# GpSimd's second-half router bias moved behind a wait for VectorE's one-hot in step 7

### Which function is being tuned?

```python
x = x + conv_block(ln_c(x))                     # x: (16, 64, 112, 112)
t = tokens(x)                                   # (16, 12544, 64)
n = ln_t(t)
probs = softmax(n @ router_w + router_b)        # 8 experts
top_p, top_i = top_k(probs, 2); top_p /= sum(top_p)
out = t + sum_k top_p[k] * (n @ expert_w[top_i[k]] + expert_b[top_i[k]])
# conv_block(v) = v * sigmoid(conv3x3(stack(max_c(v), mean_c(v))) + conv_b)
```

### What was edited?

In rounds 2 to 7 GpSimd now waits, late in step 7, for VectorE's `oh1_0`; the wait stands ahead of its units of that place. In every round with a C stage (2 to 8) the addition of the second half's bias moves from ahead of that wait to behind it. Round 1, which has no such units, keeps its order. No arithmetic changes.

```diff
@@ -325,7 +325,7 @@
             if r <= PAIRS and place in ROOT_END:
                 b_done(eng, r, B_DVE, ROOT_END[place])
-            if r == PAIRS and place in HALF_END:
+            if place in HALF_END and (r == PAIRS or place == 15) and r <= PAIRS:
                 b_done(eng, r, B_DVE, HALF_END[place])
@@ -1371,8 +1371,6 @@
                 elif step == 6:
                     logits_scaled(r, 1)
-                elif step == 7:
-                    logits_biased(r, 1)
                 elif step == 9:
@@ -1382,6 +1380,11 @@
+            def router_late(r, step):
+
+                if step == 7:
+                    logits_biased(r, 1)
+
@@ -1395,6 +1398,7 @@
             def early_body(r):
                 for step in range(STEPS):
                     router(r, step)
+                    router_late(r, step)
                     if step == 1:
                         to_pool(r)
@@ -1413,6 +1417,8 @@
                         vector_place(pool, r, 2 * step + 1)
                     if tail:
                         router_tail(r - 1, step)
+                    if Bp:
+                        router_late(r, step)
                     if ahead:
                         scale_unit(r, v + 1, 0)
                         scale_x(r, v + 1)
```

### What did one profiled run look like?

How to read it: one execution, slowest core, us unless ns; L and a number is a source line. 1 busy time by engine, 2 the same in 40 slices (tenths; PEclk the granted TensorE clock), 3 DMA queues, 4 the chain that set the end, 5 groups by cost and what they waited for, 6 DMA issues and landing times.

```text
span 1414.0 us, 33097 instructions
## 1 busy us (share of the span) xinstructions
PE 1310.5 (93%) x11750; PEld 620.3 (44%) x11750; DVE 1267.5 (90%) x1527; ACT 1052.3 (74%) x3950; POOL 1055.1 (75%) x643
## 2 busy tenths in 40 slices
PE   8865989999899998999899998999989998999998
PEld 8864434444344443444344443444434333333332
DVE  6787899989999899998989899998999988998887
ACT  5678878888799897988888887998879644444442
POOL 6335686778678786777958777787867779787985
PEclk9955999999999999999999999999999999999999
DMA  6442556767567675576666666676756556656774
GB/s 223 131 139 58 167 172 197 211 189 213 171 184 222 187 212 177 171 234 193 188 194 198 197 202 184 190 211 195 205 171 187 158 163 169 186 161 186 206 207 145
DMA packets 85845, 259.97 MB, mean 184 GB/s; under 512 B 13744, under 2 KB 13744, under 8 KB 85680
## 3 DMA queue, kind: packets, MB, share of 16 engines
q1 hardware_dynamic: 85680, 257.85, 61.3%
HBM read 206.42 MB, written 51.38 MB: 182 GB/s over the span
## 4 chain that ended last, share of the span: by engine, by line
PE 67%; DVE 14%; issue 8%; ACT 2%; POOL 0%; DVEq 0%; ACTq 0%; POOLq 0%
PE moe L571 40%; PE tm L496 10%; PE gb L517 9%; DVE gx L717 8%; PE tm L556 2%; PE tm L510 2%; PE moe L565 2%; PE tm L595 1%; DVE stats L694 1%; DVE ge L739 1%; DVE u L842 1%; DVE ot L730 1%; ACT sq L1004 1%; DVE oh L764 1%; DVE early_s L694 1%
## 5 line engine op out<-in xcount | busy, mean ns | idle before, releaser
L571 PE MATMUL moe<-gx,wc 128*64 128x448 f32 x3584 | 814.1, 558 | 0.0
L717 DVE TENSOR_TENSOR gx<-gb,xd 128x896 f32<-128x896 f32 x672 | 710.4, 1085 | 80.1 <-PE gb L517 73.3
L1249 POOL TENSOR_TENSOR gx<-gs,xd 128x896 f32<-128x896 f32 x224 | 469.6, 2096 | 231.9 <-ACT gs L1042 207.3
L1004 ACT ACTIVATE sq<-xct 112x64 f32<-112x64 f32 x1400 | 338.3, 245 | 8.5 <-DVE early_s L704 2.1
L1042 ACT ACTIVATE gs<-gb 128x896 f32<-128x896 f32 x224 | 205.2, 916 | 185.4 <-PE gb L517 179.2
L571 PEld LDWEIGHTS moe<-gx,wc 128*64 128x64 f32 x3584 | 222.6, 137 | 207.6 <-issue 165.3
L1004 ACT ACTIVATION_READ_ACCUMULATOR sq<-xct 112x1 f32 x1400 | 265.3, 190 | 0.0
L1266 POOL TENSOR_TENSOR tt<-xc,a1s 128x896 f32<-128x896 f32 x112 | 237.4, 2120 | 6.2 <-issue 4.5
L517 PE MATMUL gb<-s,cg 32*128 32x448 f16 x1792 | 177.5, 363 | 64.7 <-DVE gx L717 62.8
L517 PEld LDWEIGHTS gb<-s,cg 32*128 32x128 f16 x1792 | 48.1, 91 | 395.8 <-DVE gx L717 357.2
L496 PE MATMUL tm<-rhs,xa 64*112 64x74 f32 x2800 | 190.0, 278 | 10.6 <-ACT logit_mean L989 5.4
(11 more groups left out here) (95 smaller groups left out, 1119.5 us busy)
## 6 DMA issues: line engine op xcount, KB each, us to landing
xd<-in_x_dram SPq DMA_DIRECT2D x448, 224.0 KB, 4.0
xa<-in_x_dram SPq DMA_DIRECT2D x112, 448.0 KB, 4.3
xc<-in_x_dram SPq DMA_DIRECT2D x112, 448.0 KB, 4.5
out_dram<-ot SPq DMA_DIRECT2D x112, 448.0 KB, 3.4
gx<-in_const_g_dram SPq DMA_DIRECT2D x1, 384.0 KB, 5.4
cf<-in_const_f_dram SPq DMA_DIRECT2D x1, 333.5 KB, 2.8
cf<-in_L_ffn_expert_b_dram SPq DMA_DIRECT2D x12, 1.0 KB
gx<-in_L_ffn_expert_w_dram SPq DMA_DIRECT2D x1, 128.0 KB, 5.2
```

The source lines that it names most:

```text
L571: last = pe.matmul(moe[b * CH:(b + 1) * CH, c, 0:HALF], wc[:, k * CH:(k + 1) * CH], gx[:, u, b, :], start=False, stop=(k == KT - 1), skip_ ...
L717: dve.tensor_tensor(gx[:, i, :, :], gb[:, 2 * slot:2 * slot + 2, 0:HALF], xd[:, v % 2, :, c * HALF:(c + 1) * HALF], ALU.mult).then_inc(sca ...
L1004: last = act.activation(sq[:, n, :], xct[:, step % 2, n, :], ACT.Square, accum_out=to[:, 1, lo + n:lo + n + 1])
L1249: pool.tensor_tensor(gx[:, ND + j, :, :], gs[:, j, :, :], xd[:, v % 2, :, j * HALF:(j + 1) * HALF], ALU.mult).then_inc(scaled_p, 1)
```

### How long did it take before?

| what | value |
|---|---|
| time, median of 3 | 1416.53 us (1415.92 to 1417.59) |
| profiled execution | 1415.82 us, span 1414.0 us |
| TensorE matmuls busy | 1310.5 us, 93% |
| VectorE busy | 1267.5 us, 90% |
| GpSimd busy | 1055.1 us, 75% |
| ScalarE busy | 1052.3 us, 74% |
| chain that ended last | PE 67%, DVE 14%, issue 8%, ACT 2% |
| mean granted TensorE clock | 0.96 |

### Did it help?

New time over old: 0.9729, so faster.

The changed kernel takes 1378.36 us (1377.93 to 1379.11), the kernel before 1416.84 us in the same comparison: a ratio of 0.9729 (95% interval 0.9712 to 0.9746), or 38.5 us less. The profiled execution took 1378.39 us, its span is 1376.6 us.

The account below looks back on a forecast made before the run. TensorE was taken to pace ordinary steps, but step 7 to stand behind VectorE's one-hot, held by GpSimd. Six rounds at 7.3 us give 44 us, so 1416.5 - 44 = 1372.5, predicted as 1373 us, range 1364 to 1387 us.

Parts of the forecast that it names:

- The cause: Step 7, rounds 2 to 7: VectorE's one-hot lasts 6.41 us, about 5.5 us of it waiting while GpSimd works without a gap.
- The 0.87 us of round 8: VectorE's one-hot in round 8, taken as its time without the wait; the changed one should run alone in under 1 us.
- Step 7 was to take 11 to 12 us: Step 7 after the change, estimated at 11 to 12 us against 18.89 us before, a gain of 7 to 8 us.
- GpSimd was to stand still for 0.6 to 0.9 us: GpSimd, full in steps 5 to 7, waits for the one-hot; part of 0.6 to 0.9 us may come through.
- The gain for each round: Time saved in step 7 of each of six rounds: 7.3 us, so 6 x 7.3 = 44 us.
- The low clock: Stretch in step 7 where TensorE, having idled, ran at its lower clock; counted with the stall in the 8.0 us extra.
- The rival, that the stall only moves: GpSimd's later run catches another VectorE router operation, wait lost on top: 5 us, 1422 us; chance of over 0.2% slower 0.03.

### Why was the prediction right, and which term was mis-sized?

The prediction was 1373 us with a range of 1364 to 1387 us; 1378.4 us were measured. The time fell because VectorE's one-hot of step 7 no longer stands for 5.8 us in each of six rounds while GpSimd works without a pause, and because TensorE then no longer idles behind it and its clock no longer falls.

**The cause.** The prediction said that the one-hot waits for as long as GpSimd works without a gap. That is right, and shown. In rounds 2 to 7 VectorE's first one-hot, which takes 0.62 us alone, took 6.41 us, because GpSimd went from the bias addition into a unit and the product of x with no pause. The change lets GpSimd pause once, and the one-hot runs in 0.62 us. Adding nothing but that wait, with the bias addition left ahead of it, gave 1377.8 us, no different from the full change. Moving the bias addition to step 8 without a wait gave 1371.9 us, and putting another GpSimd operation of 2.1 us in its place brought the time back to 1417.2 us and the one-hot to 6.41 us. The prediction didn't say what the two engines share. An operation with one input from SBUF in the one-hot's place took 1.08 us beside the same GpSimd run, and VectorE's scaling of units, the same kind of operation as the one-hot but with one of its two inputs in PSUM, took at most 1.093 us in all of its 672 instances in the kernel before. The conflict is thus over VectorE's second read from SBUF, and in this place it lasted as long as GpSimd's run. The 0.87 us of round 8, which the prediction took for a free one-hot, had a short wait for GpSimd in it, so the waiting was 5.8 us and not 5.5.

The Trainium skill, page "SBUF — State Buffer", section "Who interferes with whom", says that a VectorE instruction with two SBUF inputs contends with a GpSimd instruction that reads SBUF, and one with at most one such input outside the two-port modes does not; both halves agree with these runs (6.41 us against 1.08 us). Its section "Summary: rules for kernel authors" says that the second to issue "fully blocks until the first finishes". With the wait alone that agrees: the one-hot took 2.34 us, to the end of the bias addition and 0.5 us more in GpSimd's pause. In the kernel before it does not: the one-hot stayed blocked through two more operations that GpSimd started after it, 4.1 us longer (6.41 against 2.34), and there the measurement decides.

**Step 7 was to take 11 to 12 us.** Right in its size: 11.89 to 11.91 us in all six rounds. GpSimd was to stand still for 0.6 to 0.9 us, of which a part might come through; in round 3 it stood for 0.89 us. What came through did so by another way than the standstill as such: the steps beside it take 10.88 us, and the 1.0 us above that goes with VectorE's next router operation, the subtraction, being held for 1.3 us. With the bias addition in step 8 GpSimd stood still for longer, 1.58 us in round 3, nothing was held, and step 7 took 10.87 us.

**The gain for each round.** This is the term that was mis-sized: 7.3 us were put in, 6.4 us measured. The 18.89 us that step 7 took in round 3 was taken for all rounds. It was the longest of the six, which ran from 17.51 to 18.89 us with a mean of 18.28. The one-hot was the same 6.41 or 6.42 us in each; what differed was TensorE's clock behind the stall. The mean granted clock in the 8 us from TensorE's restart was 0.59 in round 3 and 0.79 in round 6, whose step was the shortest, and the six steps stand in the order of their clocks. Why it stayed low for longer in some rounds, though TensorE had idled for 4.98 to 5.00 us in each, was not found. With the mean, 6 x (18.28 - 11.9) = 38.3 us, against 38.5 us measured.

**The low clock.** Right in its sign. In the stretch behind the stall of round 3 the granted clock averaged 0.79 and TensorE did 84 matmuls in 10.8 us; after the change it was 1.00, and 106 in 10.9 us. A set of eight expert matmuls took 3.25 us behind the stall and 1.72 us at the full clock. The two levels of the clock are 1.2 and 2.4 GHz, and the clock had fallen after TensorE stood idle for 4.98 us. No run took the low clock away and left the stall, so its share was not measured apart. What can be said is this: the one-hots got 34.8 us shorter, the subtractions took 8.2 us of that back, and so some 12 of the 38.5 us came from elsewhere; of these VectorE's waits for TensorE's spread gates, down from 73.3 to 66.7 us, and for ScalarE ahead of its statistics, down from 8.4 to 6.1 us, are 8.9 us.

**The rival, that the stall only moves.** GpSimd's run, begun later, was to catch another VectorE operation, for 1422 us. It came true in a small part, and without turning the result: the run held the subtraction behind the one-hot, 2.41 us instead of 1.08, some 8 us of VectorE in all. That operation was let in when the GpSimd operation that it met had ended, so it lost 1.3 us and not 5.8; nothing in the prediction tells why it was let in there and the one-hot before was not, so in this part it had luck. Step 7 stays 1.0 us longer than with the bias addition in step 8, where nothing is held: 6 us in all, which the change leaves on the table.

**What stays open.** Why GpSimd's run shuts VectorE out for its whole length here, while elsewhere in the same kernel VectorE gets in as soon as the GpSimd operation that it met has ended, though the next stands ready (a key product of the same size and type in step 6, the subtraction in step 8, and in round 8 the one-hot itself). It isn't the moment of arrival alone: 0.24 us and 1.54 us into the first operation gave the same end. It isn't the order of the one-hot's inputs, exchanged with no effect on the 6.4 us. It isn't that the bias addition works in place or repeats an input, as a plain product of two tiles in its stead gave the same. The kind of GpSimd operation that VectorE meets first is not ruled out: where VectorE was shut out, it met an operation of the router on 112 x 896 values in f32 (the bias addition, or the product in its stead), and where it was let in between two operations without a pause, it met a unit, the product of x or a half-size operation on 112 x 448. No run separates these.

### What carries over to other kernels?

A VectorE operation that takes ten times its usual duration in one place (6.41 against 0.62 us here), with a low count of instructions beside a full busy share, may be standing: lay GpSimd's timeline beside it and see whether it ends when GpSimd's run ends. Where VectorE must read two tensors from SBUF, a natural pause of GpSimd at that moment can be worth more than work that fills it; the best form here that computes the same was to move 2.1 us of GpSimd work to the next step, which needs no wait and was 5.9 us better than adding one. Before one round's cost is multiplied, read it in every round.

### What did the hardware show that I had not expected?

A waiting VectorE operation can be passed over at two GpSimd boundaries in a row, and held 4.1 us longer than by the operation that it first met, with the same 6.40 to 6.42 us in all six rounds and in three kernels: the one before, the one with the one-hot's inputs exchanged, and the one with another GpSimd operation in place of the bias addition. After the same idle time of TensorE, 4.98 to 5.00 us, the granted clock of the next 8 us was anything from 0.59 to 0.79, and with it the steps, of the same work, differed by 1.4 us. And an operation taken away from a full-looking engine can leave a pause where none was seen: GpSimd, busy for 13.10 of the 13.10 us from 354.30 to 367.40 in round 3 of the kernel before, waited 1.58 us for ScalarE in step 7 once the bias addition was gone.
